# Expert loop: the transposition of the routing weights moved behind the second first-layer product, its copy behind the gelu, unread products removed

**Trace summary.** One profiled execution on the slowest core, in us unless ns is written; L12 is line 12 of the kernel. 1 busy time (PEld: TensorE's weight loads), 2 busy tenths in 40 slices (PEclk: granted clock), 3 DMA queues, 4 the chain that ended last, 5 costly groups with the idle time before them and its releaser, 6 DMA issues.

```text
span 307.3 us, 9525 instructions
## 1 busy us (share of the span) xinstructions
PE 282.4 (92%) x3851; PEld 170.6 (56%) x3851; DVE 216.3 (70%) x679; ACT 151.8 (49%) x290; POOL 135.6 (44%) x155
## 2 busy tenths in 40 slices
PE   5799999987998999998799899989999999999993
PEld 2478888554565665664466565644354444444451
DVE  5986899775977976878976996562445566557872
ACT  1478252744555556546443545588845445450000
POOL 7658678798485380002242999960075000000000
PEclk9999999797999999999999999999999999999999
DMA  7343100859769569579200000000000110111111
GB/s 224 94 91 76 21 3 6 206 140 214 180 155 228 133 149 232 150 179 223 54 2 0 2 2 4 3 0 0 2 0 2 36 36 0 36 36 34 36 37 34
DMA packets 17031, 23.53 MB, mean 77 GB/s; under 512 B 8180, under 2 KB 12828, under 8 KB 16988
## 3 DMA queue, kind: packets, MB, share of 16 engines
q1 hardware_dynamic: 16220, 22.67, 29.3%
q10 hardware_dynamic: 768, 0.26, 0.5%
HBM read 20.57 MB, written 2.36 MB: 75 GB/s over the span
## 4 chain that ended last, share of the span: by engine, by line
PE 58%; DVE 16%; issue 8%; POOL 6%; DMA 6%; ACT 5%; SPq 1%; ACTq 0%; DVEq 0%; POOLq 0%
PE pair L1919 9%; PE pair L1904 9%; PE pair L1885 7%; PE pair L1699 5%; PE pair L1650 3%; POOL ln_rstd L605 3%; PE pair L1624 3%; PE pair L1504 3%; DVE scaled L843 2%; DMA c_dram<-cT 2%; PE pair L1514 2%; PE pair L1716 2%; ACT pair L1307 2%; DMA x<-in_x_dram 2%; DMA hid<-c_dram 2%
## 5 line engine op out<-in xcount | busy, mean ns | idle before, releaser
L1171 DVE SCALAR_TENSOR_TENSOR hid<-pair,neg_shift,ln_x 128x512 f32<-128x512 f32 x64 | 45.1, 746 | 30.3 <-PE pair L1904 30.3
L1307 ACT ACTIVATE pair<-pair,cols 128x512 f32<-128x512 f32 x64 | 39.5, 657 | 29.0 <-PE pair L1624 29.0
L605 POOL TENSOR_TENSOR ln_rstd<-ln_var,neg_half 128x8 f32<-128x8 f32 x16 | 26.4, 1659 | 47.0 <-DVE ln_var L865 47.0
L1624 PE MATMUL pair<-xs,w1f 64*64 64x256 f32 x512 | 35.1, 391 | 3.1 <-DVE scaled L843 2.8
L1885 PE MATMUL pair<-xs_ffn,f1f 64*64 64x512 f32 x256 | 33.7, 599 | 1.1 <-ACT hid L1414 1.0
L1650 PE MATMUL pair<-scaled,w 64*64 64x256 f32 x512 | 34.7, 387 | 0.0
L1919 PE MATMUL pair<-hid,fo 64*64 64x256 f32 x512 | 34.1, 380 | 0.6 <-DVE hid L1171 0.6
L1699 PE MATMUL pair<-xp,vconv 64*64 64x256 f32 x512 | 32.5, 401 | 0.0
L1919 PEld LDWEIGHTS pair<-hid,fo 64*64 64x64 f32 x512 | 18.6, 133 | 19.9 <-issue 10.9
L843 DVE TENSOR_TENSOR scaled<-pair,xs_ffn 128x1024 f32<-128x1024 f32 x16 | 19.5, 1220 | 9.5 <-ACT pair L1307 7.6
L843 DVE TENSOR_TENSOR scaled<-pair,hid 128x1024 f32<-128x1024 f32 x16 | 19.5, 1218 | 9.2 <-ACT pair L1307 7.5
(11 more groups left out here) (227 smaller groups left out, 541.1 us busy)
## 6 DMA issues: line engine op xcount, KB each, us to landing
xs_ffn<-c_dram SPq DMA_DIRECT2D x32, 256.0 KB, 5.6
hid<-c_dram SPq DMA_DIRECT2D x32, 256.0 KB, 5.1
out_dram<-x SPq DMA_DIRECT2D x8, 256.0 KB, 2.6
x<-in_x_dram SPq DMA_DIRECT2D x3, 512.0 KB, 7.1
x<-in_x_dram SPq DMA_DIRECT2D x2, 256.0 KB, 2.9
w1f<-in_L_ffn_w_dram SPq DMA_DIRECT2D x2, 128.0 KB
w<-in_L_ffn_w_dram SPq DMA_DIRECT2D x2, 128.0 KB
f1f<-in_L_ffn_W_dram SPq DMA_DIRECT2D x2, 128.0 KB
```

Source lines behind the costliest of these rows:

```text
L605: g.tensor_tensor(ln_rstd[:, st, b % 2, :], ln_var[:, st, b % 2, :], neg_half[:, 0:T2], ALU.pow).then_inc(ln_rstd_ready[st], 1)
L1171: v.scalar_tensor_tensor(out=hid2[:, n % 2, u, :].rearrange("p (j n) -> p j n", j=2), in0=h, scalar=neg_shift2[:, k, u:u + 1], in1=w, op0= ...
L1307: s.activation(h, h, ACT.Gelu, bias=cols[:, e:e + 1]).then_inc(hidden_gelu, 1)
L1624: last = t.matmul(pair[N % 2][halves(th), i, 2 * P * u:2 * P * (u + 1)], w1f[halves(i), C * e:C * (e + 1)], xs[halves(i), b % 3, 2 * P * t ...
```

**Old kernel.**

| what | value |
| --- | --- |
| time, median of 3 runs | 309.3 us |
| profiled execution, own time | 309.05 us |
| its span | 307.3 us |
| granted TensorE clock, mean | 0.989 |
| TensorE products busy | 282.4 us (92%) |
| VectorE busy | 216.3 us (70%) |
| ScalarE busy | 151.8 us (49%) |
| gelu halves, L1307, x64 | 39.5 us, 657 ns each |
| scalings, L843, x32 | 39.0 us, 1.22 us each |
| DMA from 60 to 150 us | mean 178 GB/s |

**Computes.**

```python
logits = tokens @ router_w.T
rw, re = top_k(softmax(logits), 2)
rw = rw / max(rw.sum(-1), 1e-12)
combine = zeros((N, 8)).at[arange(N)[:, None], re].set(rw)
out = tokens
for e in range(8):
    h = gelu(tokens @ w1[e] + b1[e])
    out = out + combine[:, e:e+1] * (h @ w2[e] + b2[e])
```

**Patch.** In each block from b = 1 on, TensorE transposes the weights of block b + 1 after the two products moe_second(b - 1, 2) and moe_first(b, 1) instead of before them. ScalarE copies and writes them after gelu(b, 1) instead of before it. The two unread products of block NB - 2, with their wait, are gone.

```diff
@@ ScalarE
                     gelu(b, 0)
-                    if b + 1 < NB:
-                        c_copy(b + 1)
                 if b == NB - 1:
                     ln_square(0, 0)
                 gelu(b, 1)
+                if b and b + 1 < NB:
+                    c_copy(b + 1)
                 if b:
                     evac_y(b - 1)
                 gelu(b, 2)
@@ TensorE
             for b in range(NB):
                 if b:
                     moe_first(b, 0)
-                    if b == NB - 2:
-                        pe.wait_ge(moe_added, b - 1)
-                        unread(bank[6], 4 * P)
-                        unread(bank[6], 3 * P)
+                    moe_second(b - 1, 2)
+                    moe_first(b, 1)
                     if b + 1 < NB:
                         moe_c(b + 1)
-                    moe_second(b - 1, 2)
-                    moe_first(b, 1)
                     moe_second(b - 1, 3)
                     if b + 2 < NB:
                         moe_logits(b + 2)
```

**Outcome.** New time over old: 1.0083, so slower.

The changed kernel takes 311.53 us (median of 18 runs, 308.87 to 316.79) against 308.79 us of the kernel before in the same job (18 runs, 307.19 to 316.32). The ratio is 1.0083 with a 95% interval of 1.0055 to 1.0110: the kernel became about 2.6 us slower. Timed once more in a later job beside the kernel before, the same code gave 1.0064 (1.0038 to 1.0091).

What follows compares the result with a forecast made beforehand. The prediction took the broadcast loads, whose drain times the write's landing, to bound the loop's end, absorbing the compute saving. It summed 309.3 - 0 + 0.3 to about 309.6 us, range 306.0 to 313.0.

Steps and rivals of the forecast that it cites:

- That the loads set the end of the loop: Expert loop's end: loads catch up with compute; a load releases the last block's first scaling, 4.65 us after issue.
- That the saving in the blocks is real but is taken back: Six blocks: TensorE saves 0.91 us each, up to 5.5 us by compute alone, but blocks then wait for loads.
- That a slightly later write does not move the last loads: Last loads: write lands only when the previous block's 2 MB of loads has drained, so moving it changes 0 us.
- its 0.3 us: First moved write, issued close to the drain: may start its loads some 0.5 us later; the sum adds 0.3 us.
- The term put at nothing: Last block's loads: an earlier or slightly later write was claimed not to move them, so no delay.
- The prediction's delay of the write itself: Each block's write, now behind a first-layer product and two 0.66 us gelu halves, leaves about 2 us later within its block.
- a minor path that was named: TensorE: longer waits for loads could lower its granted clock for a stretch, some 313 us; slower by over 1%: chance 0.26.
- The unread products: Unread products on TensorE: removing their 1.77 us gains nothing, as it lies in the wait for the last loads.

**Why the prediction was right in its result and short in its size.**

The prediction said 309.6 us, within 1% of the time before, as the loads would take back what the order saves. Measured was 311.5 us against 308.8, a ratio of 1.0083 (1.0055 to 1.0110) and 1.0064 when timed again: inside the range and within 1%, but a real loss of 2 to 2.6 us where 0.3 was forecast.

The main cause of the loss is that the write of the last block's routing weights leaves later relative to the loads of the block before, so that the last block waits longer for its own loads. With the transposition, copy and write for this one block back in their old place, and everything else of the change kept, the kernel took 309.0 us against 309.73 before, a ratio of 0.9988 (0.9954 to 1.0021). That the old place removes the loss is shown by this run; that it acts through the loads is read from single profiled executions. In them the last block's scalings waited 1.35 us for loads in the kernel before and 1.19 with the place restored, but 2.40 to 4.01 us in the four executions with the whole new order.

**That the loads set the end of the loop: right for most executions.** In eight of nine profiled executions of kernels with all their loads, the last block's first scaling was released by a load. In the ninth, of the kernel before with only the last write moved, no scaling waited for a load. With half of the loads left out the kernel before fell from 309.96 to 306.80 us, a ratio of 0.9919 (0.9880 to 0.9958). The own time was always 159.1 us more than the start of the last block's last scaling.

**That the saving in the blocks is real but is taken back: right in its mechanism.** With half of the loads left out of both kernels, the changed order took 302.84 us and the old one 306.80, 4.0 us less. With all loads the changed kernel was 1.58 us ahead at block 3's first scaling, 0.08 at block 5's and 0.83 behind at block 6's. Its scalings waited 13.4 us for loads against 2.6 before. The size was too large: 0.91 us per block, six times, was taken from block 2, and so was the repeat of 11.7 us for the compute. In the kernel before, the first scalings of blocks 2 to 5 were 11.70, 11.16 and 11.16 us apart. With half the loads the old order repeated after 11.69, 11.16 and 11.16 us and the new one after 10.81, 10.82 and 10.81: a gain of 0.88 us once and of 0.35 in the two after it. The new order waits for something else there; what, was not tried.

**That a slightly later write does not move the last loads: the step that failed.** The prediction took the write to land when the loads ahead had drained, wherever it is issued. It put the last loads' delay at nothing; its 0.3 us stood for the first moved write only. The traces bear the rule out over most of its range: of 56 writes in the profiled executions 53 left 4.62 to 10.39 us after the first load of the block before, and with them the next loads started 12.1 us after the previous ones on average (11.0 to 12.95), wherever the write stood. It fails for an early write. With the three writes that left 3.35 to 4.32 us after it, the next loads started after 10.07 to 11.29 us. The last write of the kernel before was one of these three, at 4.32 us, and its gap was 11.29 us; the change moved it to 5.85 us (5.17 in a second execution), and the gap became 12.95 us (12.06). The term put at nothing measured 1.66 us in the first two profiles that are compared. The six executions with this write at 5.17 us or later, and all loads issued at once, averaged 12.4 us against 11.1 in the two with it earlier, 1.3 us more. Nothing in the prediction distinguished an early write from a late one. The prediction's delay of the write itself, about 2 us within its block, was near: against the block's first scaling it was 1.72 us in block 2 (1.86 - 0.14).

The Trainium skill, DMA: Bandwidth & Descriptors, section Queues, rings and completion order, says that the increment of a semaphore lands only after every earlier write from the same DMA engine, across its queues. The traces agree as far as they go: a write took 1.86 us where the DMA engines were idle and 5.8 to 7.5 us for the last block's write in seven executions, issued 3.35 to 6.66 us after the first of the loads ahead of it. That this rule is the cause isn't shown. A kernel that held back the last quarter of the loads until the write had landed had it landed after 5.28 us instead of 7.10, and the last loads' gap was 11.53 us, but its held loads came late and it stayed at a ratio of 1.0056 (1.0022 to 1.0090).

**The clock: a minor path that was named, and came about in part.** The prediction put the slow side at longer waits of TensorE that lower its clock. In the changed kernel's last block TensorE waited 1.88 and 1.99 us for scaled operands, the granted clock of 140 to 150 us was 0.83 instead of 1.00, sixteen records of a product took 1.96 us instead of 1.09, and the block's four scalings spread over 8.36 us instead of 7.64. In the second profile of the changed kernel TensorE waited 2.84 us there, the granted clock from 140 to 144 us was 0.63, and sixteen records took 1.72 us. The fence is its timeline, TensorE alone.

```profile
139.18 1.72 PE L1624 MATMUL pair<-xs,w1f 64*64 64x256 f32 x16 [2.84 <-DVE scaled L843]
```

The Trainium skill, TensorE: Matmul & The Clock Gate, section Part 1, names two levels of the engine's clock gate, 1.2 and 2.4 GHz; the trace agrees, 1.96 to 1.09 being nearly two. The 0.72 us follows from the late loads, but it is not the main loss. Both executions with the unread products put back waited for the last loads too, 2.90 and 4.01 us against 3.07 and 2.40, but kept a clock of 1.00 in the last block, and that kernel was no faster.

**The unread products: no part in the time.** They were said to lie in the wait for the last loads. Removed alone from the kernel before they gave a ratio of 0.9990 (0.9950 to 1.0030). Put back into the changed kernel they gave 1.0059 (1.0032 to 1.0085) against its own 1.0064 in the same job.

What stays open: moving the last write alone, in the kernel before, gave only 1.0033 (0.9999 to 1.0067), not resolved from no change, and its profiled execution didn't wait for loads at all. This would fit a late write that costs time only where the compute has caught up with the loads; in the old order that isn't shown. How often the kernel before has an early write in executions that were not profiled isn't known either. With the unread products alone removed, the last write was late in the one profiled execution (6.28 us, a gap of 12.06), an earlier block had the short gap of 10.07 us, and the kernel was no slower. And why the gap shortens only for the earliest writes wasn't tried.

**What to carry to other kernels.**

Where a small write sits between two bursts of loads, and the loads are what ends the loop, the write's place relative to the loads' issue is the price to look at, not its place in the compute. Measure it as the distance from the first load issued to the write, in every block and not in one alone, and ask whether the change takes an early write away: here 3.4 to 4.3 us gave gaps of 10.07 to 11.29 us, and anything from 4.6 to 10.4 us gave about 12.1. A saving in compute is worth something only until the transfers are met: leave half of them out of both kernels, and the difference between the two shows what the saving is worth, here 4.0 us, none of which reached the kernel with all its loads.

**What was not expected of the hardware.**

A write of 2 x 16 KB took 1.86 us from issue to the next loads where the DMA engines were idle (in the halved changed kernel, 84.04 to 85.90). It took 5.8 to 7.5 us in the seven executions that had all 2 MB of loads issued at once and in which it left 3.35 to 6.66 us after the first of them. In stretches of 4 us in which the DMA engines were busy throughout, they moved 227 to 246 GB/s in all these kernels. And in the two profiles compared first the loads do not start closer together when the compute is faster: in the changed kernel blocks 3 to 6 were 12.14, 12.12 and 12.31 us apart, in the kernel before 12.52, 12.13 and 12.14.
